# Routing in groups of pairs beside the attention, with a region of rows for each expert

### Which function is being tuned?

```python
# 64 images, 49 patches of each: 3136 tokens of width 192; 12 heads; 8 experts of hidden width 768
h = patch_embedding(x)                                   # layernorm of the patch, then a matmul
h = h + attention(layernorm(h))                          # within each image of 49 tokens
xt = layernorm(h).reshape(-1, d)
logits = xt @ Ws + bs
probs = softmax(logits);  routes = argmax(probs);  prob_max = max(probs)
y = gelu(xt @ W1[e] + b1[e]) @ W2[e] + b2[e]             # of the chosen expert e
h = h + y * prob_max
```

### What was edited?

Routing is split into 12 groups of 4, 2 or 1 pairs, and each group is chosen, ranked and placed while later pairs are in attention. Each expert has its own region of 3200 rows in DRAM, so a token's position is its expert's region plus the number of earlier tokens of that expert. GpSimd scatters three numbers for each token (row, probability, row again) to that position, one DMA for a pair, 28 of the 32 in the steps of attention and 4 behind them. The region memory is filled with blanks at the start. The first 8 of the 32 tiles are the first tile of each expert, whatever the counts; only the other 24 are worked out from the counts. SyncE reads each tile's list back from DRAM. The probabilities' matmuls, the one-hots and their products are gone. ScalarE runs one Gelu ahead of the tiles, and TensorE runs 40 matmuls whose result is not used, after the counts; the filler matmuls in attention end two pairs earlier.

```diff
+MORE = TILES - EXPERTS
+REGION = -(-TOKENS // TILE) * TILE
+SORTED = EXPERTS * REGION
+ID, PROB, AT = 0, 1, 2
+ENDS = (4, 8, 12, 16, 20, 24, 26, 28, 29, 30, 31, 32)
+GROUPS = tuple(zip((0,) + ENDS, ENDS))
+LATE = 28
...
+def group_at(step, lag):
+
+    return next((n for n, (_, end) in enumerate(GROUPS) if end <= LATE and end - 1 + lag == step), None)
+
+
+def late_group_at(step, lag):
+
+    return next((n for n, (_, end) in enumerate(GROUPS) if end > LATE and end - 1 + lag == step), None)
+
+
...
+def scatter_order():
+
+    order, at = {}, 0
+    for step in range(PAIRS + 4):
+        placed = [end for _, end in GROUPS if end - 1 + (7 if end <= LATE else 6) < step]
+        order[step] = range(at, min(at + (1 if step < PAIRS - 7 else 2), max(placed, default=0)))
+        at = max(at, order[step].stop)
+    return order, at
+
+
+def tiles_loop(eng, body, table_ready):
 
     for i in range(-2, 3):
         body(fixed_steps(i, TILES))
+    eng.wait_ge(table_ready, 1)
...
+        def expert_of(eng, t):
+
+            if isinstance(t.n, int) and t.n < EXPERTS:
+                return t.n
+            return eng.value_load(eid[0:1, bass.ds(t.n, 1)], min_val=0, max_val=EXPERTS - 1)
...
+                    if isinstance(t.n, int) and t.n == 2:
+                        sp.wait_ge(sorted_out, 16 * PAIRS)
+                        for e in range(EXPERTS):
+                            load_picks(e, 1, e * REGION, pick_in[e])
+                        sp.wait_ge(more_ready, 1)
+                        for i in range(MORE):
+                            at = sp.value_load(base[0:1, i:i + 1], min_val=0, max_val=SORTED)
+                            load_picks(EXPERTS + i, 1, at, more_in)
...
+            def rank(n, at):
+
+                first, end = GROUPS[n]
+                size = end - first
+                pe.wait_ge(ssub, min(at, PAIRS))
+                pe.wait_ge(r_oh, n + 1)
+                at_least(pe, r_summed, n)
+                at_least(pe, rows_placed, n)
+                dst = rank_ps.rearrange("p (a e) -> p a e", e=EXPERTS)
+                mm = pe.matmul(dst[:, 0:size], before_b[:, :], r_ohb[:, first:end], start=True, stop=False)
+                for lag in range(1, size):
+                    pe.matmul(dst[:, lag:size], valid_b[:, :], r_ohb[:, first:end - lag], start=False, stop=False)
+                mm = pe.matmul(dst[:, 0:size], valid_b[:, :], r_sums[:, n:n + 1].to_broadcast([128, size, EXPERTS]),
+                               start=False, stop=True)
+                mm.then_inc(r_rank, 1)
...
-                    if p.n >= ALONE:
+                    if ALONE <= p.n < PAIRS - 2:
...
-            pe.wait_ge(r_counts, 2)
-            flat = r_ohb[:].rearrange("p a e -> p (a e)")
-            pe.matmul(s_bank[0][:, 0:PAIRS * EXPERTS], before_b[:, :], flat, start=True, stop=True)
-            pe.matmul(s_bank[1][:, 0:PAIRS * EXPERTS], valid_b[:, :], r_ohb[:].rearrange("p a e -> p e a"), start=True, stop=True)\
-                .then_inc(r_sb, 1)
-
-            def place(values, dst, ready, done):
-
-                for n in range(PAIRS):
-                    if n % 8 == 0:
-                        pe.wait_ge(slots_ready, n // 8 + 1)
-                        pe.wait_ge(ready, n // 8 + 1)
-                    mm = pe.matmul(dst[:, 0:TILES * (values.stop - values.start)], slot_oh[:, n, :],
-                                   tile_v[:, n, values, :].rearrange("p v t -> p (v t)"),
-                                   start=(n == 0), stop=(n == PAIRS - 1))
-                mm.then_inc(done, 1)
-
-            place(INDEX, o_ps, index_ready, index_placed)
-
+            for n, (_, end) in enumerate(GROUPS):
+                if end - 1 + 6 > PAIRS + 3:
+                    rank(n, PAIRS)
+            pe.wait_ge(r_summed, len(GROUPS))
+            pe.wait_ge(oT_done, PAIRS)
+            pe.wait_ge(pt_sb, 2 * PAIRS)
+            pe.matmul(count_ps, valid_b[:, :], r_sums[:, len(GROUPS)], start=True, stop=True).then_inc(counted, 1)
+            for i in range(40):
+                pe.matmul(pt_ps[i % 2][:, 384:512], ident, ident, start=True, stop=True)
...
-                        place(PROB, o_ps, prob_ready, prob_placed)
...
+            def route_exps(n):
+                first, end = GROUPS[n]
+                act.wait_ge(r_shifted, n + 1)
+                act.activation(r_ex[:, first:end], r_sh[:, first:end], ACT.Exp).then_inc(r_exp, 1)
...
+            act.activation(gelu_table[:], cst[:, C_EPS], ACT.Gelu)
...
+            def sort_rows(p):
+
+                pool.wait_ge(rows_placed, group_of(p) + 1)
+                pool.wait_ge(blank_in, 16)
+                pool.wait_ge(named_set, 1)
+                pool.indirect_dma_start(sorted_dram[:, :], bass.IndirectOffsetOnAxis(ap=sorted_at[:, p:p + 1], axis=0),
+                                        named[:, p, :], None, bounds_check=SORTED - 1, oob_is_err=False)\
+                    .then_inc(sorted_out, 16)
...
+                for p in order.get(step[0], ()):
+                    sort_rows(p)
...
-            pool.wait_ge(places_done, 1)
-            tile_values(pool, INDEX, index_ready)
-
-            pool.wait_ge(idx_done, 1)
+            for p in range(sorted_in_steps, PAIRS):
+                sort_rows(p)
...
+                if isinstance(t.n, int) and t.n < EXPERTS:
+                    pool.wait_ge(pick_in[t.n], 16)
+                else:
+                    pool.wait_ge(more_in, 16 * MORE)
                 apart(pool)
-
-                pool.tensor_copy(g_at[t.slot][:], gather_at[:, bass.ds(t.n, 1)]).then_inc(g_at_done, 1)
+                pool.tensor_copy(g_at[t.slot][:], pick[:, bass.ds(t.n, 1), AT]).then_inc(g_at_done, 1)
...
+            def top_logit(n):
...
+                first, end = GROUPS[n]
+                dve.wait_ge(lg_done, end)
+                tops[n] = issue(dve.tensor_reduce(r_mx[:, first:end], logits[:, first:end], AX, ALU.max))
+
+            def shift_logits(n):
+                first, end = GROUPS[n]
+                top = over(r_mx[:, first:end], end - first)
+                need(tops[n])
+                dve.tensor_tensor(r_sh[:, first:end], logits[:, first:end], top, ALU.subtract).then_inc(r_shifted, 1)
+                weighed[n] = issue(dve.tensor_tensor(r_eq[:, first:end], logits[:, first:end], top, ALU.is_equal))
+
+            def weigh_choices(n):
+                first, end = GROUPS[n]
+                need(weighed[n])
+                weighed[n] = issue(dve.tensor_tensor(
+                    r_w[:, first:end], r_eq[:, first:end],
+                    cst[:, C_FIRST].unsqueeze(1).to_broadcast([128, end - first, EXPERTS]), ALU.mult))
+
+            def top_choice(n):
+                first, end = GROUPS[n]
+                need(weighed[n])
+                weighed[n] = issue(dve.tensor_reduce(r_wm[:, first:end], r_w[:, first:end], AX, ALU.max))
+
+            def choose(n):
+                first, end = GROUPS[n]
+                need(weighed[n])
+                dve.tensor_tensor(r_ohb[:, first:end], r_w[:, first:end], over(r_wm[:, first:end], end - first), ALU.is_equal)\
+                    .then_inc(r_oh, 1)
...
+            def offset(n):
+                first, end = GROUPS[n]
+                dve.wait_ge(r_rank, n + 1)
+                sums[n] = issue(dve.tensor_tensor(
+                    r_off[:, first:end], rank_ps.rearrange("p (a e) -> p a e", e=EXPERTS)[:, 0:end - first],
+                    cst[:, C_BASE].unsqueeze(1).to_broadcast([128, end - first, EXPERTS]), ALU.add))
+
+            def own_offset(n):
+                first, end = GROUPS[n]
+                need(sums[n])
+                sums[n] = issue(dve.tensor_tensor(r_pos4[:, first:end], r_off[:, first:end], r_ohb[:, first:end], ALU.mult))
+                dve.wait_ge(r_exp, n + 1)
+                weighed[n] = issue(dve.tensor_reduce(r_den[:, first:end], r_ex[:, first:end], AX, ALU.add))
+
+            def position(n):
+                first, end = GROUPS[n]
+                need(sums[n])
+                sums[n] = issue(dve.tensor_reduce(r_posf[:, first:end], r_pos4[:, first:end], AX, ALU.add))
+                need(weighed[n])
+                dve.reciprocal(named[:, first:end, PROB], r_den[:, first:end])
+
+            def place_rows(n):
+                first, end = GROUPS[n]
+                need(sums[n])
+                dve.tensor_copy(sorted_at[:, first:end], r_posf[:, first:end]).then_inc(rows_placed, 1)
...
+                if now is not None:
+                    top_logit(now)
+                if then is not None:
+                    choose(then)
+                if p := pair(0):
+                    top_scores(p)
+                if placing is not None:
+                    offset(placing)
                 if p := pair(0):
                     shift_scores(p)
+                if now is not None:
+                    shift_logits(now)
+                if then is not None:
+                    count_choices(then)
```

(209 more changed lines are left out.)

105 lines of the change are left out of this document (30 added, 75 removed).

### What did one profiled run look like?

The page is one execution under the profiler, slowest core; times in us unless marked ns, Lnnn a source line. Parts: engine busy times, 40 slices in busy tenths (PEclk is TensorE's granted clock), DMA queues, the critical chain, the costliest instruction groups (busy, mean ns, idle before and its releaser), DMA issues.

```text
span 467.3 us, 13159 instructions
## 1 busy us (share of the span) xinstructions
PE 409.3 (88%) x4202; PEld 369.4 (79%) x4203; DVE 262.8 (56%) x706; ACT 234.4 (50%) x611; POOL 235.4 (50%) x576
## 2 busy tenths in 40 slices
PE   4899989999999999999977950189999999999992
PEld 3589879989899898998966840179899999999992
DVE  5865666677776777677644659623434343343431
ACT  2358867877787777877545320024242424333330
POOL 4035545765666666666634434633455555454332
PEclk9899989999999999999977885569999999999997
DMA  8964535546555555553231213134656454646520
GB/s 218 319 196 140 172 116 168 142 137 202 145 141 181 147 155 141 177 166 97 77 116 48 57 35 101 18 97 123 188 147 190 141 183 135 197 145 193 165 94 5
DMA packets 35632, 65.59 MB, mean 140 GB/s; under 512 B 5158, under 2 KB 23014, under 8 KB 35578
## 3 DMA queue, kind: packets, MB, share of 16 engines
q1 hardware_dynamic: 32360, 58.92, 42.0%
q0 software_dynamic: 3072, 5.76, 4.3%
q10 hardware_dynamic: 146, 0.22, 0.2%
HBM read 52.58 MB, written 13.03 MB: 140 GB/s over the span
## 4 chain that ended last, share of the span: by engine, by line
PE 77%; DVE 6%; issue 5%; POOL 4%; DMA 3%; ACT 2%; SPq 1%; POOLq 0%; DVEq 0%; ACTq 0%
PE p_ps L761 14%; PE y_ps L545 13%; PE p_ps L592 7%; PE s_ps L625 5%; PE s_ps L743 5%; PE y_ps L743 5%; PE j_ps L685 4%; PE p_ps L656 4%; PE o_ps L672 4%; PE p_ps L598 4%; PE s_ps L749 3%; PE y_ps L749 3%; DMA w_sb<-wtok 2%; PE j_ps L733 2%; PE p_ps L645 2%
## 5 line engine op out<-in xcount | busy, mean ns | idle before, releaser
L545 PE MATMUL y_ps<-weff,x_mem 121*128 121x193 f32 x400 | 70.9, 329 | 0.0
L761 PE MATMUL p_ps<-w_sb,qk_all 128*128 x384 | 69.4, 331 | 0.2 <-issue 0.2
L545 PEld LDWEIGHTS y_ps<-weff,x_mem 121*128 121x128 f32 x400 | 66.0, 192 | 0.6 <-issue 0.6
L761 PEld LDWEIGHTS p_ps<-w_sb,qk_all 128*128 128x128 f32 x384 | 61.6, 190 | 2.9 <-issue 1.1
L795 ACT ACTIVATE sq<-x_mem 121x1024 f32<-121x1024 f32 x25 | 51.6, 2075 | 0.7 <-DMA x_mem<-xcol 0.7
L893 ACT ACTIVATE qk_all<-y_ps,b_sb 128x128 f32<-128x128 f32 x96 | 26.6, 376 | 48.0 <-PE y_ps L749 48.0
L893 ACT ACTIVATE qk_all<-s_ps,b_sb 128x128 f32<-128x128 f32 x96 | 26.6, 376 | 44.2 <-PE s_ps L749 44.1
L839 ACT ACTIVATE pr<-pr 128x588 f32<-128x588 f32 x32 | 22.6, 705 | 50.4 <-DVE pr L1072 50.4
L1002 POOL DMA_INDIRECT out<-qk_all,s_at x32 | 32.3, 1008 | 29.4 <-POOL s_at L999 28.3
L991 POOL DMA_INDIRECT qk_all<-token_rows,g_at x32 | 31.9, 998 | 25.5 <-POOL g_at L988 25.5
L592 PE MATMUL p_ps<-xnT,wqkv_sb 97*128 97x128 f32 (+1 forms) x300 | 39.7, 281 | 5.2 <-ACT xnT L804 5.2
(11 more groups left out here) (166 smaller groups left out, 847.0 us busy)
## 6 DMA issues: line engine op xcount, KB each, us to landing
x_mem<-w SPq DMA_DIRECT2D x32, 576.0 KB
x_mem<-xcol SPq DMA_DIRECT2D x25, 512.0 KB, 4.0
token_embed<-emb SPq DMA_DIRECT2D x24, 292.0 KB, 2.3
vb<-token_embed SPq DMA_DIRECT2D x64, 73.5 KB
w_sb<-w SPq DMA_DIRECT2D x24, 192.0 KB, 3.0
w_sb<-wtok SPq DMA_DIRECT2D x8, 336.0 KB, 6.7
token_rows<-row SPq DMA_DIRECT2D x64, 39.0 KB
hin<-token_embed SPq DMA_DIRECT2D x64, 38.3 KB
```

The source lines that it names most:

```text
L545: pe.matmul(y[:, 0:DIM + 1], xt[b.ring][:, c, :], weff[:, c, :], start=(c == 0), stop=(c == CHUNKS - 1))
L761: mm = pe.matmul(out_ps[t.par][:, 0:DIM], hT[t.par][:, f, :], w2_sb[:, bass.ds(e, 1), f, :].rearrange("p e d -> p (e d)"), start=(f == 0), ...
```

### How fast was the old version?

| what | value |
|---|---|
| median of 3 runs | 470.12 us (464.75 to 472.37) |
| the profiled execution | 469.14 us |
| its span in the profile | 467.3 us |
| TensorE (PE) busy | 409.3 us, 88% |
| VectorE (DVE) busy | 262.8 us, 56% |
| ScalarE (ACT) busy | 234.4 us, 50% |
| GpSimd (POOL) busy | 235.4 us, 50% |

### What was predicted before the run?

TensorE's matmuls bound attention, the routing chain the gap behind it. Gains of about 5 (chain), 3 (probabilities) and perhaps 1 us (Gelu table), less 3 for rank matmuls, net about 6 to 7: 463 us, range 452 to 473.

### What happened to the run time?

Slower: a run takes 7.4% more time than it did.

The changed kernel takes 503.11 us (median of 4 runs, 499.58 to 504.33) and the kernel before 469.43 us (4 runs, 464.75 to 472.37). The ratio is 1.074, with a 95% interval of 1.064 to 1.085: 34 us slower. The profiled execution has a span of 500.7 us, beside 467.3.

A forecast was written before the change was run, and what follows sets the result against it.

The forecast's parts named there:

- 26 scatters on GpSimd: Beside attention: with some 160 small VectorE operations, most expected to hide in time left idle by TensorE's matmuls.
- the first trip of a list: Behind the last scatter: reading the picks back from DRAM, a DMA trip put at the gather's 3.3 us.
- The gap behind the last logits: Last logits to first expert matmul: 22.6 us in place of 27.3, a gain of about 5.
- the end of the last scatter: After the last logits: some twelve dependent small VectorE operations, a rank and about six scatters with their issue, 8 us.
- two DMA trips: Behind the last logits: the last scatter lands and the picks are read back, 3.3 us each.
- the first expert matmul: End of the gap behind the last logits: the first gathers and their turning stay ahead of it, 8 us.
- dropping the probabilities' matmuls: In the expert tiles: placing matmuls for the probabilities, 2.27 us, and about 0.7 us of copies and adds go; gain 3.
- The small VectorE operations and the rank matmuls: Beside attention: some 160 VectorE operations mostly hide; 44 rank matmuls at about 0.07 us cost 3 us of TensorE.
- The strongest way to the other side: In attention: in-order queues delay the softmax 0.5 us in 32 pair steps, 16 us more, near 480 us; slower: 0.09.

### Why was the prediction wrong?

The prediction was 463 us, a gain of 6 to 7; the kernel took 503.1, a loss of 34.

**The main cause is the scatters on GpSimd, beside attention.** The prediction said that 26 scatters on GpSimd would mostly hide, because GpSimd was busy only 38.6 of 60 us there and TensorE 58.2; they stood in its sum at nothing. That step failed. With all scatters moved behind attention, and everything else of the routing left beside it, the time from just ahead of the first scatter to the last logits fell from 173.8 to 152.9 us, beside 150.6 in the kernel before: the scatters cost 20.9 us there, of the 34. The busy share was the wrong thing to read. GpSimd and VectorE pass work to and fro in a loop (softmax division, block statistics, embedding, scores, row statistics, next division) that took about 7.6 us without the scatter (an estimate, the 8.97 us of a turn less 1.33), against the 7.93 us that TensorE needed. There were 0.3 us to spare in a step, and a scatter puts 1.33 us into the loop. So steps took about 9 us, and the loop set the pace, not TensorE. About 1.3 us came on top in one step in which the granted clock fell and TensorE led again.

**It is GpSimd's time, not the transfers.** With a multiplication and a small copy, together of nearly the scatter's length, in each scatter's place, and no transfer there, 15 pair steps took 122.3 us, beside 123.9 with scatters and 107.1 before, and it was 175.0 us to the last logits, beside 173.8 with scatters. The Trainium skill says, in "DMA: Bandwidth & Descriptors", section "SWDGE vs HWDGE vs iDMA", that DMAs issued from GpSimd have their descriptors computed by software on its own cores. The trace agrees in so far as a scatter of 128 rows of 12 bytes keeps GpSimd itself busy for 0.97 to 1.19 us, and a gather of 128 full rows for about 1.0; what fills that time no run here shows.

**The second cause was not in the prediction at all.** SyncE reads back the lists of the 24 later tiles one by one, at addresses from a register, ahead of the weights for tile 2. They leave 1.1 us apart, from 316.1 to 341.8 us, the weights at 342, and TensorE waits 13.2 us and then starts tile 2 at a granted clock of 0.50, 1.2 GHz (twelve matmuls in 2.90 us, where they took 1.50 at 1.00 in the kernel before). With eight reads at fixed addresses in their place (a kernel that leaves out the tokens of an expert beyond its first 512) the wait was gone, tile 2 came 12.2 us after tile 0 in place of 25.6, and the span fell from 500.7 to 487.8 us. The prediction priced the first trip of a list by its landing time and did not price 32 issues on one queue. The Trainium skill holds, in "DMA: Bandwidth & Descriptors", section "Issuing engines are not separate DMA queues", that the time to start a DMA is usually small beside the DMA. Here it is not: these reads leave 1.1 us apart and land after 1.7 us as a median, and as they leave one behind the other, it is the 1.1 us that add up, to 26.

**What was right.** The gap behind the last logits was forecast at 22.6 us and took 21.0 (27.2 before), and its terms held too: 8.1 us to the end of the last scatter where 8 were forecast, 5.4 to the first list in place where two DMA trips were put at 6.6, and 7.5 to the first expert matmul where 8 were. From the first tile's first expert matmul to the second's it takes 6.05 us in place of 8.38, a gain of 2.3 where 3 were forecast for dropping the probabilities' matmuls. The small VectorE operations and the rank matmuls did hide, as forecast: choices, ranks and positions beside attention cost 2.3 us together, where 3 were forecast for the rank matmuls. The strongest way to the other side, in-order queues that delay each of 32 pair steps by 0.5 us, 16 us in all, named the right kind of mechanism at too low a price: the delay is about 1.0 us in a full step, 0.86 as a mean of four steady ones, and 20.9 us in all. The prediction did not follow the queues' order to see that it would happen.

**What is open.** From tile 2 on the changed kernel takes 5.3 us more. Of that 2.2 us are tile 2's own first matmuls at the lower clock, and 2.6 us lie behind the end of the last output scatter (8.1 us in place of 5.5), which no run varied. Whether the 24 reads cost so much by their number or by their addresses from a register is open too.

### What carries over to other kernels?

Before work is put on an engine that "has idle time", follow the loop of dependences in which that engine stands and compare the time of one turn with the step of the engine that sets the pace; the difference, here 0.3 us in a step although GpSimd was only 64% busy, is all that is free. What stands behind an issue in an engine's queue waits for it, as the weights of tile 2 did for 32 reads: count the issues and put the transfer that is needed next ahead of the ones that are needed later. Work that takes many small instructions may hide well, as the choices did here, while one instruction of 1.3 us in a tight loop may not.

### What was not expected of the hardware?

- TensorE's granted clock rose during the 40 matmuls whose result is not used, but was down again when the first tile came. By the stretches of the changed kernel (start and end, length, busy us of PE, PEld, DVE, ACT and POOL, granted clock as a share of 2.4 GHz, DMA share, GB/s):

```profile
302.00:306.00 4.00, 4.00 (x20) 4.00 (x21) 3.69 (x20) 0.51 (x2) 3.08 (x4) 0.50 0.74 266
306.00:310.00 4.00, 4.00 (x37) 4.00 (x37) 0.42 (x2) 0.00 (x0) 1.46 (x2) 0.99 0.06 10
310.00:314.00 4.00, 3.11 (x28) 2.92 (x27) 0.00 (x0) 0.00 (x0) 0.18 (x1) 1.00 0.07 1
314.00:318.00 4.00, 0.00 (x0) 0.00 (x0) 0.05 (x1) 0.00 (x0) 2.37 (x4) 0.79 0.36 37
318.00:320.60 2.60, 0.66 (x2) 0.24 (x2) 1.34 (x5) 0.00 (x0) 1.59 (x3) 0.50 0.35 69
320.69:325.00 4.31, 4.31 (x24) 3.99 (x24) 0.00 (x0) 0.00 (x0) 2.72 (x5) 0.50 0.35 50
```

  They run from 302.0 to 313.1 us, and from about 306 us on the granted clock is at full speed, 2.4 GHz; TensorE idles until 318.5, and the first tile finds it at 0.50, 1.2 GHz, with 2.93 us for twelve matmuls just as in the kernel before. The second tile, which there took 1.60 us behind the placing matmuls, takes 2.93 as well. No run leaves the 40 matmuls out.
- In two of the three kernels with longer steps, TensorE's granted clock fell too: a mean of 0.86 (between 1.2 and 2.4 GHz) from 180 to 205 us in the changed kernel and with a multiplication and a small copy in each scatter's place. It was 1.00 there in the kernel before, with the scatters moved behind attention, and with the multiplication alone in their place, whose steps are nearly as long (8.9 us). Ahead of the fall, from 182.5 to 187.5 us, TensorE was busy 3.3 of 5 us in the changed kernel; with the multiplication alone it was busy 3.4 of 5 us from 187.5 to 192.5 us, and the clock stayed.
- A plain multiplication of 603 columns on GpSimd takes 1.19 us and puts 1.16 us into the loop, nearly as much as a scatter that moves 1.5 KB (1.33).
